# A first turn in two halves, earlier scales of the weights, and scalar operands for bias steps, in an attention and feed-forward kernel

**Trace summary.** How to read it: one execution, slowest core, us unless ns; L and a number is a source line. 1 busy time by engine, 2 the same in 40 slices (tenths; PEclk the granted TensorE clock), 3 DMA queues, 4 the chain that set the end, 5 groups by cost and what they waited for, 6 DMA issues and landing times.

```text
span 131.1 us, 3224 instructions
## 1 busy us (share of the span) xinstructions
PE 121.9 (93%) x1020; PEld 71.0 (54%) x1020; DVE 108.1 (82%) x227; ACT 89.3 (68%) x162; POOL 91.7 (70%) x203
## 2 busy tenths in 40 slices
PE   7999799999978989998999899999999999999990
PEld 2377363647555845543554647374645334788670
DVE  4388897999797998969999999899999769868342
ACT  4142469586989969877789337566579977557960
POOL 3559595998576889898888898987464703889200
PEclk9999999999999999999999999999999999999999
DMA  3887868235040432000000011010111010022213
GB/s 95 239 311 276 253 193 282 78 49 172 5 157 13 155 81 91 13 15 12 16 8 19 10 23 43 23 48 20 43 23 42 3 45 0 0 86 79 98 64 120
DMA packets 9888, 10.82 MB, mean 83 GB/s; under 512 B 3728, under 2 KB 7568, under 8 KB 9872
## 3 DMA queue, kind: packets, MB, share of 16 engines
q1 hardware_dynamic: 7692, 8.13, 20.6%
q10 hardware_dynamic: 2180, 2.50, 6.5%
HBM read 7.87 MB, written 2.10 MB: 76 GB/s over the span
## 4 chain that ended last, share of the span: by engine, by line
PE 72%; DVE 11%; SPq 4%; issue 4%; DMA 3%; ACT 2%; DVEq 0%; ACTq 0%
PE P_S L836 13%; PE P_PJ L912 9%; PE P_AT L902 9%; PE P_S L824 7%; PE P_H L949 7%; PE P_S L959 5%; PE P_AT L959 4%; PE P_S L830 4%; DVE NMAX L528 4%; PE P_QT L949 4%; PE P_PJ L996 3%; DMA QT<-NMT 3%; PE P_QT L819 3%; SPq L320 2%; SPq L280 2%
## 5 line engine op out<-in xcount | busy, mean ns | idle before, releaser
L528 DVE TENSOR_REDUCE NMAX<-P_S 128x8 f32<-128x1024 f32 x32 | 38.7, 1210 | 5.0 <-PE P_S L824 2.9
L670 ACT ACTIVATE PR<-P_S 128x1024 f32<-128x1024 f32 x32 | 32.5, 1021 | 14.9 <-PE P_S L836 14.7
L836 PE MATMUL P_S<-QT,KT 32*128 32x512 f32 x128 | 33.8, 638 | 2.8 <-DVE NMAX L528 1.8
L714 ACT ACTIVATE HF<-P_H,B,SC 128x512 uint16<-128x512 f32 (+1 forms) x24 | 16.9, 706 | 9.0 <-PE P_H L949 8.5
L824 PE MATMUL P_S<-KT,QT 32*128 32x128 f32 x256 | 18.6, 282 | 0.5 <-ACT QT L676 0.5
L912 PE MATMUL P_PJ<-WCT,ONT 128*128 128x256 f32 x64 | 17.2, 391 | 1.0 <-DVE ONT L569 0.9
L830 PE MATMUL P_S<-KP,QT 32*128 32x256 f32 x128 | 18.1, 400 | 0.0
L824 PEld LDWEIGHTS P_S<-KT,QT 32*128 32x128 f32 x256 | 15.6, 186 | 4.0 <-issue 2.0
L902 PE MATMUL P_AT<-PR,V 128*32 128x512 f32 x128 | 17.0, 604 | 0.1
L836 PEld LDWEIGHTS P_S<-QT,KT 32*128 32x128 f32 x128 | 9.2, 183 | 13.2 <-issue 11.4
L418 POOL TENSOR_SCALAR VE<-MV,SC 128x1 f32<-128x1 f32 x16 | 5.1, 322 | 12.3 <-DVE MV L554 11.1
(11 more groups left out here) (106 smaller groups left out, 214.6 us busy)
## 6 DMA issues: line engine op xcount, KB each, us to landing
out_x<-X SPq DMA_DIRECT2D x16, 128.0 KB, 1.9
X<-in_x SPq DMA_DIRECT2D x3, 512.0 KB, 5.6
W1R<-in_w1t ACTq DMA_DIRECT2D x2, 512.0 KB, 6.3
W2R<-in_w2t ACTq DMA_DIRECT2D x2, 512.0 KB, 4.7
KP<-in_kp SPq DMA_DIRECT2D x2, 512.0 KB, 3.9
QT<-NMT SPq DMA_DIRECT2D x63, 2.0 KB
V<-in_v SPq DMA_DIRECT2D x2, 256.0 KB, 4.5
KT<-in_kt SPq DMA_DIRECT2D x1, 512.0 KB, 4.2
```

Source lines behind the costliest of these rows:

```text
L528: vec.tensor_reduce(NMAX[:, b % 2, 2 * HG * j:2 * HG * (j + 1)].rearrange("p (g h) -> p g h", h=HG), P_S[:, 2 * j:2 * j + 2, :].rearrange( ...
L670: sc.activation(PR[:, b % 2, 2 * j:2 * j + 2, :], P_S[:, 2 * j:2 * j + 2, :], ACT.Exp).then_inc(pr_done, 1)
L714: sc.activation(HF[:, i % 4, 0:size(i // NF) * S], h_bank(i), ACT.Relu, bias=B12[:, f:f + 1], scale=SC[:, CH:CH + 1]).then_inc(relu_done, 1)
L836: return mm(P_S[:, g, :], KT[rows, b, :], QT[rows, b % RING, :, :].rearrange("p h s -> p (h s)"), start=True, stop=True, tile_position=(32 ...
```

**Old kernel.**

| | us |
|---|---|
| median of 3 runs | 132.05 (131.98 to 132.24) |
| the profiled execution: its time | 132.95 |
| its span | 131.1 |
| PE / PEld busy | 121.9 / 71.0 |
| DVE (VectorE) busy | 108.1 |
| ACT (ScalarE) busy | 89.3 |
| POOL (GpSimd) busy | 91.7 |

**Task.**

```python
# x: (16, 128, 256); ctx: (16, 128, 64); 16 heads of 16 in 4 groups
q = layernorm(x)                                   # split to (b, g, h, s, 16)
scores = einsum('bghsd,bgtd->bghst', q, ctx) / 4   # k = v = ctx, one per group
att = einsum('bghst,bgtd->bghsd', softmax(scores), ctx)
x = x + att @ Wc.T + bc
def fake_quant(x, scale, lo, hi): return clip(round(x / scale), lo, hi) * scale
y = layernorm(x)
sw1, sw2 = max(abs(W1)) / 7, max(abs(W2)) / 7      # scales of the weights
h = fake_quant(y, s1, -8, 7) @ fake_quant(W1, sw1, -8, 7).T + fake_quant(b1, s1 * sw1, int32)
h = fake_quant(relu(h), s2, 0, 15)
x = x + h @ fake_quant(W2, sw2, -8, 7).T + fake_quant(b2, s2 * sw2, int32)
```

**Patch.** The first Q is turned in two halves, into P_QT and P_AT, each copied to QT by itself, and the first scores wait for the half that they read. VectorE makes the first variance instead of GpSimd, computes the statistics of batches 2 and 3 before the second norm, and clears NMAX earlier; GpSimd's first norm waits for VectorE's second. Nine zeros stand at the start in place of ten, those behind the first turn and of periods 0 and 4 are gone, and five stand in period 2 between maxima and exponents. The maximum over rows is taken in period 4 before the division, turned after that period's scores, and the weights' scales and the first scaled quarter are made in period 4. Two bias steps take their scale as a scalar operand of tensor_scalar.

```diff
-        SCALE = {5: [(0, 0), (0, 1), (0, 2)], 6: [(0, 3), (1, 0), (1, 1)], 7: [(1, 2), (1, 3)]}
-        IDLES = {0: (0, 2), 1: (0, 3), 2: (2, 2), 3: (2, 1), 4: (2, 0)}
+        SCALE = {4: [(0, 0)], 5: [(0, 1), (0, 2)], 6: [(0, 3), (1, 0), (1, 1)], 7: [(1, 2), (1, 3)]}
+        IDLES = {1: (0, 3), 2: (2, 2), 3: (2, 1)}
...
             def rstd1(a, b, c):
-                pool.wait_ge(mv1_done, b)
-                pool.tensor_scalar(VE1[:, a:b], MV1[:, a:b, 1], EPS, float(HD), ALU.add, ALU.mult).then_inc(ve1_done, 1)
-                pool.wait_ge(ve1_done, c + 1)
+                if a == 0:
+                    pool.wait_ge(ve0_done, 1)
+                else:
...
             def norm1(b):
...
+                if b == 2:
+                    pool.wait_ge(q_done, 2)
...
-                        pool.tensor_tensor(B, B, SC[:, RSS + n:RSS + n + 1].to_broadcast(list(B.shape)), ALU.mult).then_inc(done, 1)
+                        pool.tensor_scalar(B, B, SC[:, RSS + n:RSS + n + 1], 0.0, ALU.mult, ALU.add).then_inc(done, 1)
...
+            def first_variance():
+                dve.wait_ge(mv1_done, 1)
+                vec.tensor_scalar(VE1[:, 0:1], MV1[:, 0:1, 1], EPS, float(HD), ALU.add, ALU.mult).then_inc(ve0_done, 1)
...
+            vec.memset(NMAX[:, :, :], 0.0).then_inc(pads_ready, 1)
             stats1(0, 1)
+            first_variance()
             norm1(0)
             stats1(1, 2)
+            stats1(2, 4)
             norm1(1)
-            vec.memset(NMAX[:, :, :], 0.0).then_inc(pads_ready, 1)
-            stats1(2, 4)
...
+                if p == 4:
+                    max_over_rows()
                 if there(p - 3):
                     divide(p - 3)
-                if p == 5:
-                    scales_of_weights()
                 row_max(p, 1)
                 turn_max(p)
                 if p == 4:
-                    max_over_rows()
+                    scales_of_weights()
...
+            def first_q_out():
+                act.wait_ge(qt0_done, 1)
+                sc.copy(QT[:, 0, 0:2, :], P_QT[:, 0:2 * S].rearrange("p (h s) -> p h s", h=2)).then_inc(qts0_done, 1)
+                act.wait_ge(qt_done, 1)
+                sc.copy(QT[:, 0, 2:4, :], P_AT[:, 0:2 * S].rearrange("p (h s) -> p h s", h=2)).then_inc(qts_done, 1)
...
-            q_out(0)
+            first_q_out()
...
                     squares2(p - 4)
+                if p == 4:
+                    act.wait_ge(mx_done, 1)
+                    sc.copy(MXB[:, :], MX1[:, :].to_broadcast([128, 128])).then_inc(mxb_done, 1)
...
-                if p == 4:
-                    act.wait_ge(mx_done, 1)
-                    sc.copy(MXB[:, :], MX1[:, :].to_broadcast([128, 128])).then_inc(mxb_done, 1)
                 for w, c in SCALE.get(p, ()):
                     w_scaled(w, c)
-                    if p == 5 and c == 0:
+                    if w == c == 0:
                         scales_of_sums()
...
+            def first_q_turn():
+                pe.wait_ge(q_done, 1)
+                for hh in (0, 1):
+                    last = tr(P_QT[:, hh * S:(hh + 1) * S], Q[:, 0, hh, :, :].rearrange("p g d -> p (g d)"), IDF[:, :])
+                last.then_inc(qt0_done, 1)
+                for hh in (2, 3):
+                    last = tr(P_AT[:, (hh - 2) * S:(hh - 1) * S], Q[:, 0, hh, :, :].rearrange("p g d -> p (g d)"), IDF[:, :])
+                last.then_inc(qt_done, 1)
...
                 if j == 0 and 2 <= p < 6:
                     maxima(p, j)
+                    if p == 2:
+                        for _ in range(5):
+                            zeros(P_H)
                     exponents(p, j)
...
-                        pe.wait_ge(qts_done, p + 1)
+                        if p == 0:
+                            pe.wait_ge(qts0_done, 1)
+                        else:
+                            pe.wait_ge(qts_done, p + 1)
...
+                            if p == 0 and j == 0 and hh == 2:
+                                pe.wait_ge(qts_done, 1)
...
-            for _ in range(10):
+            for _ in range(9):
                 zeros(P_PJ)
...
-            q_turn(0)
-            for _ in range(2):
-                zeros(P_PJ)
+            first_q_turn()
             for p in range(NB):
                 scores(p, 0)
                 if there(p - 3):
                     attend(p - 3, units_before[p])
-                if p == 5:
-                    pe.wait_ge(mxb_done, 1)
-                    tr(P_H[:, 0:128], MXB[:, :], IDF[:, :]).then_inc(amb_done, 1)
...
                 scores(p, 1)
+                if p == 4:
+                    pe.wait_ge(mxb_done, 1)
+                    tr(P_H[:, 0:128], MXB[:, :], IDF[:, :]).then_inc(amb_done, 1)
```

More of the change, by code:

```diff
@@ L144, in xattn_ffn @@
         st1_done, mv1_done, ve1_done, rs1_done, nm1_done, q_done = (sem(n) for n in ("st1_done", "mv1_done", "ve1_done", "rs1_done", "nm1_done", "q_done"))
+        ve0_done = sem("ve0_done")
         sum1_done, ssq1_done = sem("sum1_done"), sem("ssq1_done")
+        qt0_done, qts0_done = sem("qt0_done"), sem("qts0_done")
         qt_done, qts_done, xb_done = sem("qt_done"), sem("qts_done"), sem("xb_done")
@@ L350, in rstd1 @@
             def rstd1(a, b, c):
-                pool.wait_ge(mv1_done, b)
-                pool.tensor_scalar(VE1[:, a:b], MV1[:, a:b, 1], EPS, float(HD), ALU.add, ALU.mult).then_inc(ve1_done, 1)
-                pool.wait_ge(ve1_done, c + 1)
+                if a == 0:
+                    pool.wait_ge(ve0_done, 1)
+                else:
+                    pool.wait_ge(mv1_done, b)
+                    pool.tensor_scalar(VE1[:, a:b], MV1[:, a:b, 1], EPS, float(HD), ALU.add, ALU.mult).then_inc(ve1_done, 1)
+                    pool.wait_ge(ve1_done, c)
                 pool.tensor_tensor(RS1[:, a:b], VE1[:, a:b], HALF[:, a:b], ALU.pow).then_inc(rs1_done, 1)
@@ L396, in biases @@
                         pool.wait_ge(ch_done, 1)
-                        pool.tensor_tensor(B, B, SC[:, CH:CH + 1].to_broadcast(list(B.shape)), ALU.mult).then_inc(done, 1)
+                        pool.tensor_scalar(B, B, SC[:, CH:CH + 1], 0.0, ALU.mult, ALU.add).then_inc(done, 1)
                     pool.wait_ge(done, k + 1)
```

**Effect.** The kernel needs nearly the same time, 0.42% more.

| | before | after |
|---|---|---|
| median of 16 runs each, us | 132.23 | 132.63 |
| ratio after / before | | 1.0042 (95%: 1.0021 to 1.0062) |
| the profiled execution: its time, us | 132.95 | 132.52 |
| its span, us | 131.1 | 130.7 |

The kernel became slower by 0.4%, about 0.55 us.

The account below looks back on a forecast made before the run. The prediction took a dependent chain at the start, then VectorE's reductions and TensorE alternating nearly without slack, as the bound. 132.05 - 0.8 (start) + 0.1 (period 4) - 0.1 (dropped zeros) = about 131.25 us, range 130.5 to 132.2.

Parts of the forecast that it names:

- The start gains about 0.9 us at the first row maxima: Start, batch 0: both row maxima begin some 0.9 us earlier, the second near 8.7 us in place of 9.59.
- The DMA of the first maxima follows to about 14.5: Start, batch 0: the landing of the row maxima's DMAs, before the first exponents, moves from 15.35 to about 14.5 us.
- Most of that is carried on, 0.8 us: After the start: VectorE's reductions and TensorE alternate nearly without slack, so most of the gain stays: -0.8 us.
- Period 4 nets 0 to 0.2 us of loss: Periods 4 and 5: three VectorE operations leave period 5, exponentials come over 1 us later; net 0 to +0.2 us.
- Two dropped zeros in period 4 give 0.1 us: Period 4: leaving out two zero matmuls on TensorE may give 0.1 us.
- The bias steps are worth 0: GpSimd's bias steps: a few tenths of a microsecond off the path, so 0.
- Fewer zeros might leave TensorE slow: TensorE: fewer zero matmuls could leave it slow for longer; no size given.
- The rival named in the prediction: Late exponentials hold period 5 by 1 us, first DMAs land no earlier than 15: about 132.4 us; slower given 0.15.

**Why the prediction was wrong.**

The prediction was 0.8 us faster: 0.8 gained at the start, 0.1 by dropped zeros, 0.1 lost by moving the scales of the weights into period 4. The kernel became about 0.55 us slower.

The main cause is ScalarE's order in period 4. The first scaling of weights (0.81 us) and four scales of one or two columns (0.97 us together) now stand ahead of exponentials whose scores were ready at 33.92 us; the exponentials started at 35.11, and the scores that reuse their banks followed them. With that work alone put back behind the exponentials, everything else of the change kept, the kernel was faster than before in both series (ratios 0.9895 and 0.9964). Run side by side, the change as it stands was 0.81% slower than that version, about 1.06 us.

- **The start gains about 0.9 us at the first row maxima: right in three of five profiles.** With the new start the second row maximum moved from 9.59 to 8.70, 8.70 and 8.72 us, but only to 8.99 and 9.08 in two, one of them the first profile of the change. In these two the first two transposes of Q took 0.67 and 0.68 us in place of 0.42. The half copy saved 0.21 us (0.59 to 0.38), where 0.25 was said. The kernel before with the change's start alone was 1.2% faster (0.8 to 1.6), in the series in which the kernel before was slowest.
- **The DMA of the first maxima follows to about 14.5: right.** The first exponents began at 14.35 to 14.89 in five profiles with this start, after 15.40 and 15.03 before.
- **Most of that is carried on, 0.8 us: not in every execution.** By period 3 the lead over the first profile of the kernel before was 0.49 to 0.99 us in four of the five profiles (0.36 less over its second), and in the fifth it was a lag of 0.33. The sum had no term for the load of W2, the second weights. VectorE's search of the weights, brought forward, meets the landing of the first half of W2: in the five profiles it waited there 2.20, 0.44 and 0.18 us, and twice not to be seen, and the longest wait took the whole lead. What the start was worth thus differs between executions. Seven of the 24 executions of the change that the ratios keep took 133.08 to 133.75 us, the others at most 132.86, and the profile with the long wait is of one of the seven (133.34); whether the load was late in the other six was not measured.
- **Period 4 nets 0 to 0.2 us of loss: this is the step that failed.** The delay of the exponentials was seen ("over 1 us later") and was 1.2 us, but it was set off against VectorE's three small operations leaving period 5. By the start of the transposition of each period's maxima, both profiles of the change lost 0.6 us from period 3 to 6, against 0.03 with ScalarE's work put back, and the timed difference was about 1.06 us. VectorE's saving is real: with ScalarE's work put back, 0.71 us came back in period 5. In the change only 0.16 did, since the next row maximum waited for the scores, and these for ScalarE. The chain of waits shows it: 31.2 to 36.1 us is ScalarE's alone.
- **Two dropped zeros in period 4 give 0.1 us: not shown.** They were not dropped alone in any run.
- **The bias steps are worth 0: not contradicted.** As a scalar operand the step took 0.28 us for 8 columns (0.20 before) and 0.48 for 256 (0.61 before). It was not run alone, and it shifts the GpSimd operations that meet VectorE's in period 9.
- **Fewer zeros might leave TensorE slow: seen at the first transposes, but not tied to fewer zeros.** Besides the slow first transposes in two profiles, the four transposes behind ten zeros, on the old start with the scales moved, took 1.06 us, against 0.82 and 0.79 in the two profiles of the kernel before. The granted clock does not tell these apart: it reads 1.00, the 2.4 GHz level, in every stretch looked at, also where a zero matmul took 0.45 us (4.45 for ten, at the start) in place of 0.25 (1.25 for five, in period 2). The first 16 score matmuls that follow took 1.16 us in every profile.

The rival named in the prediction, late exponentials together with heavy loads, 132.4 us, was the nearer one, and its first half came true; it named the DMA of the maxima, landing no earlier than 15 us, where the load of W2 was the one that came late.

Not all of the 1.06 us is traced. The wait for ScalarE accounts for 0.6 us by period 6. Another 0.39 arises in period 9, where two VectorE operations that ran beside GpSimd operations took 1.24 us together in the change and 0.85 with ScalarE's work put back; after that the difference shrinks again. Over periods 3 to 15 the two pairs of profiles differ by 0.53 and 0.78 us.

The move of the scales alone, on the old start, made no measurable difference (0.9989, 0.9962 to 1.0016). Its trace shows the same loss in periods 4 to 6 (0.43 us), and in period 9 a gain of 0.57, which is what the same two VectorE operations became shorter (1.41 to 0.84 us). So in that trace the wait for ScalarE is paid for in period 9, where on the new start the kernel with the move gained 0.18 and the one without ScalarE's part of it 0.57. Whether the timed executions balance in this way is argued from one trace and not shown, so why the move cost about 1.06 us on the new start and nothing on the old stays open.

**What to carry to other kernels.**

An engine takes its work in the order written: filler moved forward is free only if it fits in the idle time ahead of the next operation that others wait for, here 0.41 us for 1.7 us of filler. Follow the delay of that operation to what waits behind it, here 1.2 us of delay and 0.6 us lost two periods later, and do not set off savings of an engine that would then wait. When a start is brought forward, look for the next load that the new order will reach first, and take several profiles before believing a gain the size of its jitter.

**What the runs showed of the hardware.**

A VectorE operation can take longer beside a GpSimd operation with which it shares no data. The quantisation HM of period 9 (VectorE) took 0.42, 0.66 or 0.99 us for the same shape. Timeline of the kernel before:

```profile
59.40 0.73 POOL L386 TENSOR_TENSOR B<-B,TB 128x256 f32<-128x256 f32 x1
59.42 0.99 DVE L578 TENSOR_SCALAR HM<-HF 128x1024 bf16<-128x1024 uint16 x1
```

Of the change:

```profile
59.30 0.40 POOL L392 TENSOR_SCALAR TB<-B 128x256 f32<-128x256 f32 x1
59.32 0.66 DVE L590 TENSOR_SCALAR HM<-HF 128x1024 bf16<-128x1024 uint16 x1
```

With ScalarE's scaling back in period 5:

```profile
58.50 0.42 DVE L590 TENSOR_SCALAR HM<-HF 128x1024 bf16<-128x1024 uint16 x1
58.57 0.61 POOL L392 TENSOR_SCALAR TB<-B 128x256 f32<-128x256 f32 x1
```

In the first two GpSimd is 0.02 us ahead, and VectorE ends 0.28 us after GpSimd's end (60.41 after 60.13, 59.98 after 59.70). In the third VectorE is ahead: it takes 0.42, and GpSimd's 0.40 become 0.61. The Trainium skill, "SBUF — State Buffer", section "Who interferes with whom", says that some VectorE modes and GpSimd share a pair of ports which whoever issues first holds for its whole instruction; these rows agree. With the change's start alone GpSimd was recorded 0.01 us ahead (58.42 and 58.43), and there too VectorE took 0.42 and GpSimd the longer time, 1.02; so starts that lie this close do not tell who came first. A second operation of period 9, the product ON (VectorE), took 0.42 or 0.58 us. Of the change:

```profile
60.68 0.55 POOL L381 TENSOR_SCALAR Q<-X,NM,RS 128x256 f32<-128x256 f32 x1
60.92 0.58 DVE L575 TENSOR_TENSOR ON<-AS,RSUM 128x256 f32<-128x256 f32 x1
```

It too ends 0.27 us after GpSimd's end (61.50 after 61.23). HM and ON together took 1.41 us before, 1.24 in the change, 1.00 with the change's start alone, 0.85 with its scaling put back and 0.84 with its scales alone; against the kernel before, these four won 0.18, 0.42, 0.57 and 0.57 from period 8 to 9. In this kernel a shift of about a tenth of a microsecond between GpSimd and VectorE decides over half a microsecond in period 9.

The same 512 KB load, issued at about 11.9 us, landed within 5.1 us in one profile (by 17.00, with the change's start alone) and after 7.08 in another (the change, second profile).
